# Node lists by one-hot counts on TensorE, with edge indices loaded as rows, in a graph attention and feed-forward kernel on one Trainium2 core

**Trace summary.** How to read it: one execution, slowest core, us unless ns; L and a number is a source line. 1 busy time by engine, 2 the same in 40 slices (tenths; PEclk the granted TensorE clock), 3 DMA queues, 4 the chain that set the end, 5 groups by cost and what they waited for, 6 DMA issues and landing times.

```text
span 762.7 us, 11825 instructions
## 1 busy us (share of the span) xinstructions
PE 607.8 (80%) x3218; PEld 438.5 (57%) x3218; DVE 608.8 (80%) x1615; ACT 433.6 (57%) x803; POOL 543.4 (71%) x704
## 2 busy tenths in 40 slices
PE   0094999898987987987987987998758999999631
PEld 0073777676765765865775765776535555555420
DVE  3404589999798798798798798799988999999861
ACT  0020658576485585584584574676745767676630
POOL 3775577887678778778778778778767777777631
PEclk9996999999799798898997997999968999999655
DMA  6503211213113123123123122113223343323111
GB/s 125 169 2 88 83 55 48 93 55 111 56 55 111 55 68 99 58 90 99 55 80 110 56 72 92 55 55 111 92 87 122 98 139 101 137 102 111 41 43 49
DMA packets 35676, 63.47 MB, mean 83 GB/s; under 512 B 15321, under 2 KB 20441, under 8 KB 35584
## 3 DMA queue, kind: packets, MB, share of 16 engines
q0 software_dynamic: 17280, 51.97, 21.6%
q1 hardware_dynamic: 18344, 10.95, 5.0%
HBM read 37.09 MB, written 21.06 MB: 76 GB/s over the span
## 4 chain that ended last, share of the span: by engine, by line
PE 36%; DVE 22%; issue 18%; POOL 13%; ACT 6%; DMA 3%; SPq 1%; DVEq 1%; POOLq 0%; ACTq 0%
PE bank L1075 13%; PE bank L1115 5%; POOL sb L858 4%; PE bank L998 3%; PE bank L980 3%; PE bank L1093 3%; PE bank L1018 3%; DVE sb L423 3%; POOL out_dram L832 2%; DVE sb L360 2%; DVE sb L370 2%; PE bank L1106 2%; ACT sb L629 2%; ACT sb L622 2%; POOL sb L798 2%
## 5 line engine op out<-in xcount | busy, mean ns | idle before, releaser
L1075 PE MATMUL bank<-sb 128*128 128x256 f32 x640 | 157.5, 403 | 0.7 <-ACT sb L689 0.7
L1075 PEld LDWEIGHTS bank<-sb 128*128 128x128 f32 x640 | 127.0, 203 | 20.9 <-ACT sb L689 0.9
L823 POOL DMA_INDIRECT sb<-in_x_dram,sb x80 | 88.5, 1107 | 28.8 <-issue 26.3
L832 POOL DMA_INDIRECT out_dram<-sb x80 | 83.1, 1039 | 33.3 <-issue 22.7
L622 ACT ACTIVATE sb<-sb 128x512 int16<-128x512 f32 x80 | 60.6, 806 | 77.8 <-POOL sb L809 77.8
L793 POOL TENSOR_TENSOR sb<-sb 128x1024 f32<-128x1024 f32 x40 | 95.3, 2383 | 8.2 <-DVE sb L360 8.2
L644 ACT ACTIVATE sb<-bank,sb 128x256 f32<-128x256 f32 x160 | 76.9, 561 | 19.4 <-PE bank L980 19.1
L998 PE MATMUL bank<-sb 128*96 128x256 f32 x320 | 83.3, 406 | 0.8 <-issue 0.8
L798 POOL TENSOR_TENSOR sb<-sb 128x6 f32<-128x6 f32 x41 | 56.4, 1376 | 32.4 <-DVE sb L391 31.3
L1093 PE MATMUL bank<-sb 128*128 128x256 f32 x320 | 76.5, 393 | 0.8 <-ACT sb L716 0.8
L423 DVE SCALAR_TENSOR_TENSOR sb<-bank,sb 128x512 f32<-128x512 f32 x80 | 55.9, 739 | 26.3 <-PE bank L1007 26.2
(11 more groups left out here) (184 smaller groups left out, 1265.4 us busy)
## 6 DMA issues: line engine op xcount, KB each, us to landing
sb<-sb SPq DMA_DIRECT2D x10, 512.0 KB, 3.2
sb<-in_x_dram,sb POOLq DMA_INDIRECT x120, 3.7
out_dram<-sb POOLq DMA_INDIRECT x80, 3.0
sb<-in_L_gnn_Wk_dram SPq DMA_DIRECT2D x1, 1024.0 KB, 7.1
sb<-in_L_gnn_Wq_dram SPq DMA_DIRECT2D x1, 1024.0 KB, 9.4
sb<-in_L_gnn_Wv_dram SPq DMA_DIRECT2D x1, 1024.0 KB, 8.0
sb<-in_L_gnn_Wo_dram SPq DMA_DIRECT2D x1, 1024.0 KB, 5.2
sb<-in_dst_dram SPq DMA_DIRECT2D x1, 390.6 KB
```

What stands on the lines that cost most here:

```text
L823: G.indirect_dma_start(xin[par][:, j, :], None, x[:, :], bass.IndirectOffsetOnAxis(ap=rows_i[:, 2 * u + j:2 * u + j + 1], axis=0)).then_in ...
L832: G.indirect_dma_start(out[:, :], bass.IndirectOffsetOnAxis(ap=sct_i[:, 2 * u + j:2 * u + j + 1], axis=0), res[par][:, j, :], None, bounds ...
L1075: last = T.matmul(EB[m % 2][:, side * ROWS:(side + 1) * ROWS], w[:, k, m * P:(m + 1) * P], hT[:, side, k, :], start=(k == 0), stop=(k == K ...
```

**Old kernel.**

| what | value |
| --- | --- |
| time, median of 3 (lowest to highest) | 764.0 us (763.35 to 766.27) |
| the profiled execution: time, span of the trace | 764.46 us, 762.7 us |
| mean TensorE clock granted | 0.908 |
| busy: TensorE, VectorE | 607.8 us (80%), 608.8 us (80%) |
| busy: ScalarE, GpSimd | 433.6 us (57%), 543.4 us (71%) |
| indirect transfers: share of 16 DMA engines | 21.6% of the span |

**Task.**

```python
h = layernorm(x)
q, k, v = h @ Wq, h @ Wk, h @ Wv                 # 8 heads of 64
e = einsum('ehd,ehd->eh', k[src], q[dst]) / 8
attn = softmax of e over the edges with the same dst
a = segment_sum(attn * v[src], dst)              # zero for a node without edges
g = layernorm(h + a @ Wo)
g = layernorm(g + relu(g @ W1 + b1) @ W2 + b2)
x1 = x + g
out = x1 + bitlinear_ffn(layernorm(x1))          # 8-bit rows, ternary weights
```

**Patch.** Edge indices are loaded as rows of 128 consecutive entries and turned to columns by one transpose on TensorE. The node list is made without stores to a table: for each run of equal `dst`, one VectorE comparison makes a one-hot row of the high part and another one of the low part (128 values) of the place `dst - rank`; 20 accumulated matmuls count the places in a 79x128 table, a running sum along the rows and a matmul with a triangle for the rows above make the list, and a transpose turns it. The table still goes to memory once, for the edge lists. Nodes are numbered down the partitions (`p + 128 * column`) where they were numbered along the columns. The bias row of the edges (`edge_bias`) comes after the lists on VectorE, and the lists come before the weights. On TensorE the weight sum stands between the second and the third Q and K projection, and the wait for the turned weights after the first node step. `m_body(0)` is replaced on VectorE and TensorE by the calls that it made.

```diff
-            for t, v in ((dst_i, dst), (src_i, src)):
-                sp.dma_start(t[:, 0:full], v[0:full * P].rearrange("(t p) -> p t", p=P),
-                             allow_slow_non_contiguous=True).then_inc(l_in, 16)
-                sp.dma_start(t[0:rest, full:full + 1], v[full * P:E].rearrange("(p t) -> p t", t=1)).then_inc(l_in, 16)
-            sp.dma_start(nxt_i[:, 0:full], dst[1:full * P + 1].rearrange("(t p) -> p t", p=P),
-                         allow_slow_non_contiguous=True).then_inc(l_in, 16)
-            sp.dma_start(nxt_i[0:rest - 1, full:full + 1],
-                         dst[full * P + 1:E].rearrange("(p t) -> p t", t=1)).then_inc(l_in, 16)
-            sp.dma_start(dstrow_i[:, 1:E + 1], dst.partition_broadcast(HP)).then_inc(l_in, 16)
-            sp.dma_start(wide(v_dram), zcol[:]).then_inc(vz_s, 16)
+
+            sp.wait_ge(set_v, 1)
+            for at, v, n in ((0, dst, E), (SRC_AT, src, E), (NXT_AT, dst[1:E], E - 1)):
+                full = n // P
+                sp.dma_start(in_i[at:at + full, :], v[0:full * P].rearrange("(t p) -> t p", p=P)).then_inc(l_in, 16)
+                sp.dma_start(in_i[at + full:at + full + 1, 0:n - full * P], v[full * P:n].unsqueeze(0)).then_inc(l_in, 16)
             for t, v in ((wk_sb, Wk), (wq_sb, Wq)):
                 sp.dma_start(t[:], mat(v)).then_inc(qkv_in, 16)
+            sp.wait_ge(set_v, 2)
+            sp.dma_start(dstrow_i[:, 1:E + 1], dst.partition_broadcast(HP)).then_inc(row_in, 16)
...
-            sp.wait_ge(vs_s, 16 * ETILES)
-            sp.dma_start(vt[:], wide(v_dram)).then_inc(vt_in, 16)
-            sp.wait_ge(set_v, 11)
+            sp.wait_ge(tab_s, 3)
+            sp.dma_start(t_dram.rearrange("(t c) one -> t (c one)", c=P), table_i[:]).then_inc(tt_out, 16)
+            sp.wait_ge(set_v, 10)
             sp.dma_start(w2e[3 * FF + 1:, :].bitcast(F32), w2lo[3 * FF:3 * FF + 1, :]).then_inc(blo_in, 16)
-            sp.wait_ge(lists_s, 14)
-            sp.dma_start(wide(t_dram), table_i[:]).then_inc(tt_out, 16)
-            sp.wait_ge(tt_out, 16)
-            sp.dma_start(node_i[:], t_dram[0:P * NCOL, :].rearrange("(p f) one -> p (f one)", p=P)).then_inc(nt_in, 16)
...
-                dve.wait_ge(l_in, 16 * 7)
-                V.tensor_tensor(sbias[:], dstrow_i[:, 1:EPAD + 1], dstrow_i[:, 0:EPAD], ALU.not_equal)
-                V.tensor_tensor(notlast[:], nxt_i[:], dst_i[:], ALU.is_equal)
-                V.tensor_scalar(gdst_i[:], dst_i[:], 0, None, ALU.max).then_inc(lists_s, 1)
-                dve.wait_ge(lists_s, 1)
-                V.memset(sbias[:, 0:1], 1.0)
...
-                V.tensor_scalar(islast[:], notlast[:], -1.0, 1.0, ALU.mult, ALU.add).then_inc(lists_s, 1)
-                dve.wait_ge(lists_s, 2)
-                V.tensor_scalar(sbias[:], sbias[:], NEG, None, ALU.mult)
-                V.tensor_tensor(nxl[:], nxt_i[:], islast[:], ALU.subtract)
+                dve.wait_ge(l_in, 16 * 6)
+                V.tensor_copy(in_f[:], in_i[:]).then_inc(idx_s, 1)
+                dve.wait_ge(idx_pe, 1)
+                V.tensor_copy(src_i[:], TP[0][:, SRC_AT:SRC_AT + ETILES])
+                V.tensor_scalar(gdst_i[:], TP[0][:, 0:ETILES], 0.0, None, ALU.max).then_inc(idx_s, 1)
+                V.tensor_copy(dst_f[:], TP[0][:, 0:ETILES]).then_inc(idx_s, 1)
+                dve.wait_ge(idx_s, 4)
+                V.tensor_tensor(notlast[:], TP[0][:, NXT_AT:NXT_AT + ETILES], dst_f[:], ALU.is_equal).then_inc(idx_s, 1)
+                dve.wait_ge(idx_s, 5)
+                V.tensor_scalar(islast[:], notlast[:], -1.0, 1.0, ALU.mult, ALU.add).then_inc(idx_s, 1)
+                dve.wait_ge(idx_s, 6)
                 V.tensor_tensor(lastrow_i[:], gdst_i[:], islast[:], ALU.mult)
...
-                dve.wait_ge(lists_s, 3)
-                V.tensor_tensor(same_c[:], nxl[:], dst_i[:], ALU.is_equal).then_inc(lists_s, 1)
-                dve.wait_ge(set_pe, 1)
-                V.tensor_copy(tot[:], TP[1][:, 0:ETILES]).then_inc(lists_s, 1)
-                dve.wait_ge(lists_s, 5)
-                V.tensor_tensor_scan(tot_inc[:, 1:], tot[:], tot[:], tot_inc[:, 0:1], ALU.add, ALU.max).then_inc(lists_s, 1)
-                dve.wait_ge(lists_s, 6)
-                V.tensor_tensor(prefix[:], TP[0][:, 0:ETILES], tot_inc[:, 0:ETILES], ALU.add).then_inc(lists_s, 1)
-                dve.wait_ge(lists_s, 7)
+                V.tensor_scalar(epsl[:], islast[:], EPS, None, ALU.mult)
+                dve.wait_ge(idx_pe, 2)
+                V.tensor_copy(tot[:], TP[1][:, P:P + ETILES]).then_inc(idx_s, 1)
+                dve.wait_ge(idx_s, 7)
+                V.tensor_tensor_scan(tot_inc[:, 1:], tot[:], tot[:], tot_inc[:, 0:1], ALU.add, ALU.max).then_inc(idx_s, 1)
+                dve.wait_ge(idx_s, 8)
+                V.tensor_tensor(prefix[:], TP[1][:, 0:ETILES], tot_inc[:, 0:ETILES], ALU.add).then_inc(idx_s, 1)
+                dve.wait_ge(idx_s, 9)
+                V.tensor_tensor(c_e[:], dst_f[:], prefix[:], ALU.subtract).then_inc(idx_s, 1)
+                dve.wait_ge(idx_s, 10)
+                V.scalar_tensor_tensor(c_e[:], notlast[:], -float(SKIP), c_e[:], ALU.mult, ALU.add).then_inc(idx_s, 1)
                 dve.wait_ge(set_g, SET_G)
-                V.tensor_tensor(c_e[:], dst_i[:], prefix[:], ALU.subtract)
-                V.tensor_scalar(rank1[:], prefix[:], 1.0, None, ALU.add)
-                V.tensor_tensor(tidx_i[:], iota_e[:], prefix[:], ALU.subtract).then_inc(lists_s, 1)
-                dve.wait_ge(lists_s, 8)
-                V.scalar_tensor_tensor(vidx_i[:], same_c[:], float(SKIP), c_e[:], ALU.mult, ALU.add).then_inc(lists_s, 1)
+                V.tensor_tensor(tidx_i[:], iota_e[:], prefix[:], ALU.subtract)
+                dve.wait_ge(idx_s, 11)
+                V.tensor_scalar(c_128[:], c_e[:], 0.5 - P / 2, 1.0 / P, ALU.add, ALU.mult).then_inc(idx_s, 1)
+                dve.wait_ge(idx_s, 12)
+                V.tensor_scalar(c_rnd[:], c_128[:], MAGIC, None, ALU.add).then_inc(idx_s, 1)
+                dve.wait_ge(idx_s, 13)
+                V.tensor_scalar(c_hi[:], c_rnd[:], MAGIC, None, ALU.subtract).then_inc(idx_s, 1)
+                dve.wait_ge(idx_s, 14)
+                V.tensor_tensor(hot_hi, c_hi[:].unsqueeze(2).broadcast_to([P, ETILES, TR]),
+                                iota_c[:, 0:TR].unsqueeze(1).broadcast_to([P, ETILES, TR]), ALU.is_equal).then_inc(hot_s, 1)
+                V.scalar_tensor_tensor(c_lo[:], c_hi[:], -float(P), c_e[:], ALU.mult, ALU.add).then_inc(idx_s, 1)
+                dve.wait_ge(idx_s, 15)
+                V.tensor_tensor(hot_lo, c_lo[:].unsqueeze(2).broadcast_to([P, ETILES, P]),
+                                iota_c[:].unsqueeze(1).broadcast_to([P, ETILES, P]), ALU.is_equal).then_inc(hot_s, 1)
...
-                dve.wait_ge(vt_in, 16)
-                V.tensor_tensor_scan(cmax[:], vt[:], vt[:], zcol[:, 0:1], ALU.max, ALU.max).then_inc(lists_s, 1)
-                dve.wait_ge(set_pe, 2)
-                V.tensor_copy(mrow[:], FB[0][0:1, 0:P]).then_inc(lists_s, 1)
-                dve.wait_ge(lists_s, 11)
-                V.tensor_tensor_scan(prow[:, 1:], mrow[:], mrow[:], prow[:, 0:1], ALU.max, ALU.max).then_inc(lists_s, 1)
-                dve.wait_ge(set_pe, 3)
-                V.tensor_copy(carry[:], FB[1][:, 0:1]).then_inc(lists_s, 1)
-                dve.wait_ge(lists_s, 13)
-                V.scalar_tensor_tensor(table_i[:], cmax[:], carry[:, 0:1], iota_t[:], ALU.max, ALU.add).then_inc(lists_s, 1)
-                V.tensor_scalar(iota_n[:], iota_n[:], float(FREE), float(SKIP), ALU.is_ge, ALU.mult).then_inc(lists_s, 1)
-                dve.wait_ge(lists_s, 15)
-                dve.wait_ge(nt_in, 16)
-                V.tensor_scalar(rows_i[:, 0:NCOL], node_i[:], N - 1, None, ALU.min)
-                V.tensor_tensor(sct_i[:, 0:NCOL], node_i[:], iota_n[:], ALU.add).then_inc(lists_s, 1)
+                dve.wait_ge(cnt_pe, 1)
+                V.tensor_copy(table[:], FB[0][0:TR, 0:P]).then_inc(tab_s, 1)
+                dve.wait_ge(tab_s, 1)
+                V.tensor_tensor_scan(counts[:], table[:], table[:], tot_inc[0:TR, 0:1], ALU.add, ALU.max).then_inc(tab_s, 1)
+                dve.wait_ge(cnt_pe, 2)
+                V.tensor_copy(carry[:], FB[1][0:TR, 0:1]).then_inc(bias_s, 1)
+                dve.wait_ge(bias_s, 1)
+                V.scalar_tensor_tensor(table_i[:], counts[:], carry[:, 0:1], iota_t[:], ALU.add, ALU.add).then_inc(tab_s, 1)
+                V.scalar_tensor_tensor(table[:], counts[:], carry[:, 0:1], iota_t[:], ALU.add, ALU.add).then_inc(tab_s, 1)
+                V.tensor_scalar(iota_n[:], iota_n[:], float(FREE), float(SKIP), ALU.is_ge, ALU.mult).then_inc(bias_s, 1)
+                dve.wait_ge(tab_pe, 1)
+                dve.wait_ge(bias_s, 2)
+                V.tensor_scalar(rows_i[:, 0:NCOL], FB[0][:, 0:NCOL], float(N - 1), None, ALU.min)
+                V.tensor_tensor(sct_i[:, 0:NCOL], FB[0][:, 0:NCOL], iota_n[:], ALU.add).then_inc(tab_s, 1)
+
```

(175 more changed lines are left out.)

8 lines of the change are left out of this document (1 added, 7 removed).

**Forecast.** The start-up, ending when TensorE begins the first V projection, was taken to set when all behind it runs; the loop keeps TensorE and VectorE about 80% busy. 764.0 - 8.4 - 13.8 = 741.8; 742 us expected, between 734 and 750.

**Effect.** The edit saved 2.5% of the run time.

The changed kernel takes 744.9 us, the median of 4 executions (742.36 to 746.4), against 764.39 us before (763.35 to 766.27). The ratio is 0.975, with a 95% interval of 0.9717 to 0.9783: a gain of 19.5 us, and of 22.1 us between the two profiled executions (spans of 762.7 and 740.6 us; the profiled execution after is the shortest of its four, whose spans reach 744.7 us).

The account below looks back on a forecast made before the run.

Parts of the forecast that it names:

- The second term: TensorE's 13.8 us wait between first Q and K projections and first V projection goes; V follows at once.
- The first term: Start-up: row loads, a TensorE turn and the bias row put off start the first edge gather 8.4 us earlier.
- the step that named its cause: Start-up: indices come element by element; the chain waits for the destination load until 15.11 us, then 2.82 us for the bias row.
- all behind the start-up moves with it: Bringing forward TensorE's first V projection, at 70.53 us, should move everything behind it.
- The clock: TensorE: an uninterrupted clock gives back about 1 us, 0.60 being granted from 60 to 70 us.
- The extra work: Two VectorE one-hot comparisons and 20 small matmuls fall before the gather lands; node table ahead of edge transposes may cost 1 us.
- The rival: Blocks of 128 neighbouring nodes cost 30 node units 0.9 us each in gather or scatter: 27 us, 769 us; slower 0.03.

**Why the prediction held, and which of its steps did not.**

The prediction was 742 us, between 734 and 750, by two terms: 8.4 us for an earlier start of the edges and 13.8 us for the wait between the first Q and K projections and the first V projection. Measured were 744.9 us. The main cause is that the start-up of TensorE is 22.7 us shorter: the first V projection starts at 47.81 us instead of 70.53 us, and the tenth block of edges is 22.8 us earlier still. Of the 22.7 us, 9.4 us are the earlier end of the first Q and K projections (47.35 instead of 56.74 us), and 13.3 us the wait behind them.

**The second term held in size: 13.8 us predicted, 13.3 us measured.** The stretch from the end of the first Q and K projections to the V projection fell from 13.79 to 0.46 us. No single part of the change did that. With counts in place of rank marks, but the list still made behind the projections and sent through memory, the stretch was 8.94 us and the kernel took 756.0 us. Without the trip through memory it was 4.69 us. With the list and the weights ahead of the end of the projections it is 0.46 us. So the trip was 4.25 us of the stretch and the place 4.23 us. The first 4.85 us are a difference between kernels that differ in more than the marks: by the two traces, 3.6 us of it lie between the projections and the store of the table, which are the load of the marks' table and the passes over it, and 0.8 us are a wait of TensorE for ScalarE behind the turns of the weights, which only the kernel before has. The marks looked like the cause, since they ended at 56.01 us, right with the projections; most of the wait lay in the serial steps behind them. In whole kernels the trip's 4 us did not show: 756.0 us with it, 755.7 us without, with V 3.1 us earlier but 2.3 us more in the stretch from the tenth block to the end (271.6 against 269.3 us). That final stretch took 271.6 us in the three profiles whose granted clock was 0.60 from 85 to 90 us behind the tenth block, the changed kernel among them, and 269.2 to 270.9 us in the other five, where it was 0.92 to 0.94; this hides differences of two or three us in one span.

**The first term held in size, 8.4 us predicted and 9.2 us measured at the landing of the gather, but the step that named its cause failed, and the size was luck in part.** The prediction said that indices come element by element and that the chain waits for that load. The load on that chain was the 390.6 KB broadcast of `dst` for the bias row, issued at 9.50 us behind the six index loads. With element loads put back alone the gather started at 10.55 us instead of 10.47 us; with the bias row and its broadcast put back ahead of the indices alone it started at 14.18 us; with both at 16.64 us, and the kernel took 748.9 us. Element loads delayed the start of the gather only as a queue ahead of the broadcast, by 2.5 us. Their issues ended at 6.9 us there, where those of the row loads ended at 3.2 us. Of the remaining 2.9 us to the 19.56 us of the kernel before, 2.76 us are the later first issue (3.79 against 1.03 us), behind a memset of the whole broadcast row that took 2.20 us; this is read from the traces, and no run changed that memset alone. So the 8.4 us, the sum of a load and the bias row, stood for three things: the broadcast and the bias row ahead of the indices (3.7 us), the queue (2.5 us) and the later issue (2.8 us). The Trainium skill (DMA: Bandwidth & Descriptors, Rules for kernel authors) says that a last dimension which is not contiguous becomes one descriptor per element. The trace agrees: with element loads put back alone, for 7,499 entries, the kernel has 14,136 packets under 512 B, and 6,589 with rows. Whether they cost anything on their own stays open. With them alone the gather landed 2.6 us later, and the V projection and the tenth block were 2.6 us later; the kernel took 742.8 us, no longer than with rows, as its final stretch was one of the short ones. And gathers ordered at the same times landed between 21.71 and 23.84 us in four kernels with row loads.

**That all behind the start-up moves with it held.** The lead was 22.7 us at the V projection, 22.8 us at the tenth block and 22.1 us at the end.

**The clock was mis-sized.** One us was given for a clock without interruption, against one us for the extra list work. In fact the first V projection ran in 3.72 us instead of 6.27 us, 2.55 us less, since before it TensorE had waited 8.56 us and the granted clock was 0.50, the lower of its two levels (1.2 GHz), from 70 to 75 us. Then the changed kernel met a low stretch of its own, 0.77 and 0.55 granted from 115 to 125 us, some 70 us behind its first V projection, where the kernel before had none; the lead fell from 25.5 to 23.1 us there. The gain was given back.

**The extra work stayed off the path, but only by its place.** The node list is done at 27.3 us, and the first turns of edges, which were thought to wait 1 us for it, start at 28.43 us and wait for ScalarE. The 2.8 us bias row starts at 27.24 us, when GpSimd has just finished scaling the first edges. Moved ahead of that by an edit that was only to move the lists, it held a 128x4 operation of GpSimd for 2.58 us instead of 0.20 us, and that kernel took 755.7 us; with the bias row moved off again it took 751.7 us, and 3.0 us of this gain were there at the tenth block.

**The rival did not come.** Nodes in blocks of 128 neighbours cost nothing: the orders of the units' gathers took 1107 ns before and 1103 ns after, those of the scatters 1039 and 1042 ns; from the order to the landing scatters took 3.0 and 2.9 us (medians); and the lead stayed at 22.8 us from the fifth to the tenth block.

Two things stay open. The median gained 19.5 us where the profiled executions gained 22.1 us: the four spans of the changed kernel lie between 740.6 and 744.7 us, and only one has a trace. And in four of the experiments, all those with a later list or with both index edits, the first matmuls of the Q and K projections ran at half the rate: 9 or 10 in the first 4 us, where the kernel before, the changed one and the other two have 19. That is the rate of the V projection of the kernel before, 9 in its first 4 us at a granted clock of 0.50, but here the records have 1.00. It cost these kernels 1.8 to 2.3 us beyond what they were built to show, and the traces do not say why.

**What to carry to other kernels.**

A wait that ends together with a slow engine's last write is not thereby that engine's: read on to the step that is really wanted, and count what is serial behind it. Here the load of the marks' table and the passes over it were 3.6 us of a wait of 13.8 us, and the order and the memory trip 8.5 us. When a load ends on the chain, look which load it is and what was issued ahead of it; one that looks slow may not be the one that is waited for. And when VectorE work is moved, look what GpSimd does at its new place.

**What the runs showed of the hardware.**

- A VectorE comparison of two 40x2560 int32 tensors (2.79 us) and a GpSimd operation on 128x4 floats do not run side by side: the latter took 2.58 us, ending with the former, and 0.20 us alone. The Trainium skill (SBUF — State Buffer, SBUF: two separate sides) says that VectorE and GpSimd share a pair of ports, which a VectorE instruction with two inputs in SBUF holds for its whole length against a GpSimd instruction that reads SBUF. The trace agrees.
- Gather orders of GpSimd took longer beside such comparisons too: the third and fourth of the first edge gather took 2.01 and 2.64 us, each ending 0.8 us behind a one-hot comparison (14.41 and 17.37 us), and 0.95 and 0.94 us in the kernel before. Whether the gather landed later for it was not tried.
- The clock of TensorE fell at the same distance behind the first V projection in every kernel that had the short start-up, put back in part or not: 0.50 to 0.63 granted in one of the two 5 us slices from 70 to 80 us behind its start, where the kernel before had 1.00. A lead won ahead of such a stretch is not the lead behind it.
